# Causal attention beside a ternary MLP: a folded group's outputs finished by one product and one sum of the whole tile on VectorE in place of four small instructions, its totals picked out by a 128x4 product

## The chip, the cores and the metric

The kernel runs on one core of one Trainium2 chip. The metric is the device time of one execution in microseconds (us); the median of the runs counts. TensorE is called PE below (its weight loads PEld), VectorE DVE, ScalarE ACT, GpSimd POOL and SyncE SP, as in the profile.

## What is computed

One block over a sequence of 4096 tokens of width 512. The input is normalised (`xn`), and three terms are added. The MLP quantises its weights to three values; the attention has 16 heads of 32 columns, rotary positions and a causal mask. All inputs are float32.

```python
def _L0_attn_ref(hidden_states, w_qkv, b_qkv):
    qkv = jnp.einsum('bsd,ed->bse', hidden_states, w_qkv) + b_qkv
    ...
    q = q * cos + _rotate_half(q) * sin
    k = k * cos + _rotate_half(k) * sin
    scores = jnp.einsum('bhqd,bhkd->bhqk', q, k) / norm
    scores = jnp.where(causal, scores, mask_value)
    attn = jax.nn.softmax(scores, axis=-1)
    out = jnp.einsum('bhqk,bhkd->bhqd', attn, v)
...
x = x + _L0_attn_ref(xn, w_qkv, b_qkv) + _L0_ffn_ref(xn, w_gate_up, w_proj)
```

## The kernel before

The program is written out by hand for each engine, with semaphores between them; four blocks follow one another: `constants` (small matrices, made on POOL), `project` (normalisation, q, k, v, rotary positions, quantised weights), `mlp` (the MLP and the residual; its result goes to DRAM as `y_heads`, one tile for each head) and `attend`. A block begins when all engines have ended the one before. The change is in `attend`, which takes from about 1100 us to the end, and adds two instructions to `constants`.

`attend` goes head by head (16), and in a head over 8 groups of 512 queries in the order 7, 6, 1, 0, 5, 2, 4, 3. Group g has g + 1 quads, a quad being 512 keys against the group's 512 queries: 36 quads a head, 576 in all. For each quad PE makes four score products (`st`, L1196; on the diagonal with a mask, L1199), ACT takes their exponentials into `p` (L1328), POOL adds `p` up over the group's quads in `acc` (L1435, 1024 columns at a time, both operands in SBUF), and PE makes the value products (`pv`, L1212). The row maxima that the exponentials need are computed ahead: PE makes the scores a second time the other way round (`max_chunk`, `mx`, L1173, mask L1176), and DVE reduces each over its row (`pmax`, L1373). Both `st` and `mx` have three PSUM banks: a fourth score product waits for ACT, a fourth maximum for DVE.

In iteration n of PE's loop stand, in turn and one for one, the four scores of quad n + 1 and the four maxima of a later quad; then possibly the turning of a folded group (`turn_group`), then the value products of none, one or two quads, then possibly the folding of a group (`fold_group`, three iterations after its diagonal quad). Folding sums a group's outputs (`num`) and totals (`den`) in the PSUM bank `misc`, with the 4 tiles of 128 queries stacked on 4 times 32 partitions; ACT copies both halves to `folds` in SBUF (L1345, [128, 256]). An iteration later `turn_group` transposes both halves back into `misc` (L1258). In the iteration after that, DVE does `add_output` in three steps, each of them behind one of that iteration's first three reductions: step 0 takes the reciprocal of the totals (L1392), steps 1 and 2 finish two tiles of 32 columns each: outputs times reciprocal plus what `yh`, the head's tile of `y_heads` in SBUF, holds (L1400). After step 2 `fold_read` lets PE use `misc` again. 126 of the 128 groups are done so; the last two come in a tail with nothing beside them. `yh` goes out by DMA from SP's queue once a head is done (`out_ready`).

DVE, ACT and POOL work their queues strictly in the order written; an instruction that waits holds up all behind it.

Of the kernel before, what the change touches and what calls it, by code (L numbers as in the profile page):

```python
# [23 lines left out]
ALU = mybir.AluOpType  # L24
ACT = mybir.ActivationFunctionType
AX = mybir.AxisListType
F32 = mybir.dt.float32
# [3 lines left out]
P = 128  # L31
# [3 lines left out]
HD = D // HEADS  # L35
# [3 lines left out]
TPG = G // P  # L39
# [50 lines left out]
def constants(nc, ctx, K):  # L90
# [6 lines left out]
    K["block1"] = sb("block1", [P, P], BF16)  # L97
    K["fold"] = sb("fold", [P, HD], F32)
    K["ones_hd"] = sb("ones_hd", [P, HD], F32)
    K["const_step"] = ctx.enter_context(nc.semaphore("const_step"))  # L100
    K["const_ready"] = ctx.enter_context(nc.semaphore("const_ready"))
    drafts = ExitStack()
    with drafts:
        draft = lambda name: drafts.enter_context(nc.sbuf_tensor(name, [P, P], F32))
        upper, lower = draft("upper"), draft("lower")
        block = drafts.enter_context(nc.Block())

        @block.gpsimd
        def _(pool):
            own = Own(pool, K["const_step"])  # L110
            own.step(pool.memset(K["ident"][:, :], 0.0))
            own.step(pool.memset(upper[:, :], 0.0))
            own.step(pool.memset(lower[:, :], 0.0))
            own.step(pool.memset(K["fold"][:, :], 0.0))
            own.step(pool.memset(K["block1"][:, :], 0.0))
            own.step(pool.memset(K["block1"][0:QGROUP, 0:QGROUP], 1.0))
            own.step(pool.memset(K["block1"][QGROUP:P, QGROUP:P], 1.0))
            own.step(pool.memset(K["ones_hd"][:, :], 1.0))
            own.step(pool.affine_select(out=K["ident"][:, :], in_=K["ident"][:, :], compare_op=ALU.not_equal,
                                        fill=1.0, base=0, pattern=[[-1, P]], channel_multiplier=1))  # L120

            own.step(pool.affine_select(out=upper[:, :], in_=upper[:, :], compare_op=ALU.is_ge,
                                        fill=MASKED, base=0, pattern=[[-1, P]], channel_multiplier=1))
            own.step(pool.affine_select(out=lower[:, :], in_=lower[:, :], compare_op=ALU.is_ge,
                                        fill=MASKED, base=0, pattern=[[1, P]], channel_multiplier=-1))
            for to, frm in ((K["identr"], K["ident"]), (K["mask_q"], upper), (K["mask_k"], lower)):
                own.step(pool.tensor_copy(to[:, :], frm[:, :]))
            for a in range(P // HD):
                own.step(pool.affine_select(out=K["fold"][:, :], in_=K["fold"][:, :],
                                            compare_op=ALU.not_equal, fill=1.0, base=-HD * a,  # L130
                                            pattern=[[-1, HD]], channel_multiplier=1))
# [829 lines left out]
def attend(nc, K, S, out):  # L961
# [91 lines left out]
    with K["scope"], ctx:  # L1053
# [13 lines left out]
        lines = [sb(f"lines{b}", [MROWS * TPG, P], F32R) for b in range(GROUPS)]  # L1067
        folds = sb("folds", [P, 2 * P], F32)
        rec = sb("rec", [P, TPG], F32)

        st = [ps(f"st{b}", [P, G], F32) for b in range(BANKS)]
        mx = [ps(f"mx{b}", [P, G], F32) for b in range(BANKS)]
        pv = ps("pv", [P, G], F32)
        misc = ps("misc", [P, G], F32)
        num, den = misc[:, 0:P], misc[:, P:2 * P]
        turned = misc[:, 2 * P:].rearrange("p (k n) -> p k n", k=2)

        ones_set = sem("ones_set")
        v_loaded = [sem(f"v_loaded{b}") for b in range(2)]
# [12 lines left out]
        folded_ready = sem("folded_ready")  # L1092
        turn_done = sem("turn_done")
        out_ready = sem("out_ready")
        dve_step, pool_step = sem("a_dve_step"), sem("a_pool_step")
        pool_gate = sem("pool_gate")
        block = ctx.enter_context(nc.Block())

# [62 lines left out]
        def _(pe):  # L1161
# [92 lines left out]
            def turn_group(n):  # L1254

                pe.wait_ge(folded_ready, group(n) + 1)
                for k in range(2):
                    last = pe.transpose(turned[:, k, :], folds[:, k * P:(k + 1) * P], K["ident"][:, :])  # L1258
                last.then_inc(turn_done, 1)

            waiting = []
            for p in range(AHEAD):
# [100 lines left out]

        @block.vector
        def _(dve):
            own = Own(dve, dve_step)

            def max_chunk(p):

# [15 lines left out]
            def add_output(n, step):  # L1385

                h, k, g, _ = quads[n]
                kk = group(n)
                products, totals = (turned[:, s, :].rearrange("p (t d) -> p t d", d=HD) for s in range(2))
                if step == 0:  # L1390
                    dve.wait_ge(turn_done, kk + 1)
                    own.later(dve.reciprocal(rec[:, :], totals[:, :, 0]))  # L1392
                    return
                if step == 1:
                    own.wait()
                    if k == 0:
                        dve.wait_ge(y_loaded[h % 2], DMA * (h // 2 + 1))
                for t in (2 * step - 2, 2 * step - 1):
                    y = yh[h % 2][:, TPG * g + t, :]
                    last = dve.scalar_tensor_tensor(out=y, in0=products[:, t, :], scalar=rec[:, TPG - 1 - t:TPG - t],  # L1400
                                                    in1=y, op0=ALU.mult, op1=ALU.add)
                if step == 2:
                    last.then_inc(fold_read, 1)
                    if k == NG - 1:
                        dve.wait_ge(fold_read, kk + 1)
                        dve.sem_inc(out_ready, 1)

            for p in range(AHEAD):
                max_chunk(p)
# [108 lines left out]
```

## Time and profile before

| | |
|---|---|
| median of 3 runs | 3166.93 us (3165.9 to 3169.8) |
| profiled execution, its own time | 3169.42 us |
| its span in the profile | 3167.6 us |
| PE busy | 3067.3 us (97%), 23931 instructions |
| PE weight loads | 2155.2 us (68%) |
| DVE busy | 2006.5 us (63%), 4114 instructions |
| ACT busy | 1688.6 us (53%) |
| POOL busy | 1779.0 us (56%), 1066 instructions |
| granted clock of PE, mean | 0.983 of full speed |

The span is what the records of the profile cover; the execution's own time has some 2 us around it. Busy times are sums over the whole span. A fully busy PE is not PE at its peak: matmuls overlap, and a record lasts longer than the distance to the next.

### The profile page before, as it was taken

Reading aid. Unit: us, or ns where it says so; the run is one execution under the profiler, and the core shown is the slowest. Engines: PE = TensorE matmul, PEld = TensorE weight load, DVE = VectorE, ACT = ScalarE, POOL = GpSimd, SP = SyncE. Lnnn points to the kernel's source line nnn. Section 1 sums busy time; section 2 is a strip of 40 time slices with the busy share of each in tenths; the row PEclk is TensorE's granted clock in tenths of the full one; section 3 lists DMA queues with packets and bytes.
Section 4 is the critical chain, followed back from the end, with each engine's and each line's share of the span. In section 5 each row is a group of like instructions: output and inputs, shape, how many; then the busy total and the mean of one; then the engine's idle time right before and its main releaser. Section 6 shows DMA issues by size and latency. Waiting matters only on the chain.

```text
span 3167.6 us, 62391 instructions
## 1 busy us (share of the span) xinstructions
PE 3067.3 (97%) x23931; PEld 2155.2 (68%) x23952; DVE 2006.5 (63%) x4114; ACT 1688.6 (53%) x3501; POOL 1779.0 (56%) x1066
## 2 busy tenths in 40 slices
PE   7999699999999999999999999999999999999998
PEld 5676588888888756666666666666666666666664
DVE  6999733333333377767667677767676767766761
ACT  5666333333333236666666656656665656656665
POOL 0000022222222257877878878778778788787786
PEclk9999899999999979999999999999999999999999
DMA  6787541111111421313313223133132131231300
GB/s 241 269 292 284 231 178 50 42 34 53 53 53 53 58 36 29 46 27 44 50 21 51 38 35 47 29 41 51 25 46 43 30 47 36 35 53 27 44 10 15
DMA packets 255778, 225.44 MB, mean 71 GB/s; under 512 B 210171, under 2 KB 211195, under 8 KB 246300
## 3 DMA queue, kind: packets, MB, share of 16 engines
q1 hardware_dynamic: 255516, 221.90, 28.8%
q8 instruction: 171, 2.80, 0.4%
q14 instruction: 91, 0.75, 0.1%
HBM read 133.24 MB, written 88.08 MB: 70 GB/s over the span
## 4 chain that ended last, share of the span: by engine, by line
PE 58%; DVE 5%; ACT 1%; issue 1%; DVEq 0%
PE mx L1173 16%; PE st L1196 16%; PE pv L1212 13%; DVE pmax L1373 4%; PE misc L1235 3%; PE misc L1241 2%; PE misc L1249 2%; DVE yh L1400 1%; PE misc L1231 1%; PE misc L1224 1%; PE st L1199 1%; PE mx L1176 1%; PE misc L1258 1%; ACT p L1328 1%; PE misc L1183 0%
## 5 line engine op out<-in xcount | busy, mean ns | idle before, releaser
L1373 DVE TENSOR_REDUCE pmax<-mx 128x1 f32<-128x512 f32 (+3 forms) x2304 | 1349.6, 636 | 587.0 <-PE mx L1173 526.2
L1328 ACT ACTIVATE p<-st 128x512 f32<-128x512 f32 (+3 forms) x2304 | 1144.3, 583 | 778.0 <-PE st L1196 590.7
L1435 POOL TENSOR_TENSOR acc<-acc,p 128x1024 f32<-128x1024 f32 x544 | 1294.2, 2379 | 77.4 <-POOL acc L1435 30.7
L1173 PE MATMUL mx<-cols 96*128 96x512 f32 (+3 forms) x2304 | 940.6, 413 | 19.1 <-DVE pmax L1373 11.6
L1196 PE MATMUL st<-cols 98*128 98x512 f32 (+3 forms) x2304 | 944.1, 412 | 5.5 <-ACT p L1328 3.5
L1196 PEld LDWEIGHTS st<-cols 98*128 98x128 f32 x2304 | 438.0, 190 | 294.4 <-issue 200.2
L1173 PEld LDWEIGHTS mx<-cols 96*128 96x128 f32 x2304 | 443.2, 192 | 175.5 <-DVE pmax L1373 107.4
L1212 PE MATMUL pv<-p,vh 128*32 128x512 f32 x3584 | 441.6, 604 | 0.0
L862 PE MATMUL gu<-m_x_hi,cols 128*128 128x512 f32 x1024 | 399.5, 390 | 20.0 <-DMA cols<-w_ternary 20.0
L863 PE MATMUL gu<-m_x_lo,cols 128*128 128x512 f32 x1024 | 399.2, 390 | 0.0
L1435 POOL TENSOR_TENSOR acc<-p 128x1024 f32<-128x1024 f32 x112 | 266.6, 2380 | 177.3 <-ACT p L1328 176.6
L917 POOL COPY sqa<-sq 128x512 f32<-128x512 f32 x8 | 4.9, 612 | 631.2 <-ACT sq L903 631.2
L920 POOL TENSOR_TENSOR sqa<-sqa,sq 128x512 f32<-128x512 f32 x120 | 156.9, 1308 | 271.2 <-ACT sq L903 271.2
L937 DVE TENSOR_TENSOR hf<-sg,gu 128x512 f32<-128x512 f32 x128 | 88.0, 687 | 277.0 <-PE gu L863 235.3
L862 PEld LDWEIGHTS gu<-m_x_hi,cols 128*128 128x128 f32 x1024 | 192.9, 188 | 60.5 <-DMA m_x_lo<-xn_split 20.4
L863 PEld LDWEIGHTS gu<-m_x_lo,cols 128*128 128x128 f32 x1024 | 192.8, 188 | 40.1
L1212 PEld LDWEIGHTS pv<-p,vh 128*32 128x32 f32 x3584 | 90.6, 109 | 170.2 <-issue 127.3
L898 ACT ACTIVATE sg<-gu 128x512 f32<-128x512 f32 x128 | 76.6, 598 | 236.2 <-PE gu L863 236.1
L875 PE MATMUL pr<-pr_wt,h_hi 128*128 128x512 f32 x512 | 200.1, 391 | 0.0
L876 PE MATMUL pr<-pr_wt,h_lo 128*128 128x512 f32 x512 | 199.4, 389 | 0.0
L941 DVE TENSOR_TENSOR h_lo<-hf,h_hi 128x512 fp32r<-128x512 f32 x128 | 137.6, 1080 | 0.0
L1231 PE MATMUL misc<-p,vh 128*32 128x128 f32 x2560 | 135.3, 273 | 0.0
(121 smaller groups left out, 3428.6 us busy)
## 6 DMA issues: line engine op xcount, KB each, us to landing
cols<-qk_split SPq DMA_DIRECT2D x192, 256.0 KB, 4.8
qk_split<-e_hi SPq DMA_DIRECT2D x64, 256.0 KB, 2.5
qk_split<-e_lo SPq DMA_DIRECT2D x64, 256.0 KB, 3.2
wq<-w_mlp SPq DMA_DIRECT2D x8, 1536.0 KB, 8.1
w_ternary<-wqo SPq DMA_DIRECT2D x16, 768.0 KB, 6.2
xg<-x SPq DMA_DIRECT2D x8, 1024.0 KB, 9.6
v_tokens<-vt SPq DMA_DIRECT2D x32, 256.0 KB, 6.3
xn_split<-x_hi SPq DMA_DIRECT2D x8, 1024.0 KB, 7.0
```

Source lines behind the costliest of these rows:

```text
L862: pe.matmul(out, w, x_hi[:, k, :], start=(k == 0), stop=False)
L863: last = pe.matmul(out, w, x_lo[:, k, :], start=False, stop=(k == KT - 1))
L875: pe.matmul(pr[t % 2][:, :], h_hi[:, j, tok], w, start=(j == 0), stop=False)
L876: last = pe.matmul(pr[t % 2][:, :], h_lo[:, j, tok], w, start=False, stop=(j == HT - 1))
L920: pool.tensor_tensor(sqa[:, :], sqa[:, :], sq[j % 2][:, :], ALU.add).then_inc(sqa_step, 1)
L1173: last = pe.matmul(mx[p % BANKS][:, 0:w], qst[b][0:ROWS, q], kst[b][0:ROWS, kc * G:kc * G + w], start=True, stop=kc < g)
L1196: last = pe.matmul(bank[:, w], kst[b][0:ROWS + MROWS, kb * P:(kb + 1) * P], qst[b][0:ROWS + MROWS, g * G + w.start:(g + 1) * G], start=Tru ...
L1212: last = pe.matmul(pv[j * HD:(j + 1) * HD, :], vh[h % 2][:, TPG * q + j, :], pt[n % RING][:, j, :], start=(q == 0), stop=(q == g - 1), ski ...
L1231: last = pe.matmul(num[tile, :], vh[h % 2][:, TPG * g + j, :], p[:, j, t * P:(t + 1) * P], start=(g == 0 and j == 0), stop=(j == t), skip_ ...
L1328: act.activation(pt[n % RING][:, j, w], st[(TPG * n + j) % BANKS][:, w], ACT.Exp, scale=SCALE).then_inc(p_ready, 1)
L1373: dve.reduce_max(pmax[k % 2][:, t, kc:kc + 1], mx[p % BANKS][:, 0:w], axis=AX.X).then_inc(mx_read, 1)
L1435: own.step(pool.tensor_tensor(out, a, b, ALU.add))
```

## The change

The second transpose of `turn_group` becomes a matrix product: the totals' half of `folds` (128x128, as weights) against `pick`, a constant [128, 4] that holds a one in row 32 * (3 - t) of column t. Its result is the four columns of totals in the order of the tiles, so DVE reads a packed [128, 4]. In `add_output` step 1 is one product of the whole tile, outputs (PSUM) times reciprocals (SBUF, each repeated over 32 columns), into a new SBUF tile `ratio` [128, 128]; step 2 is one sum of `ratio` and the 128 columns of `yh`. `fold_read` is given after step 1, `out_ready` by the last sum itself. `pick` takes a memset and an affine select on POOL in `constants`.

```diff
+    K["pick"] = sb("pick", [P, TPG], F32)
...
+            own.step(pool.memset(K["pick"][:, :], 0.0))
+            own.step(pool.affine_select(out=K["pick"][:, :], in_=K["pick"][:, :], compare_op=ALU.not_equal,
+                                        fill=1.0, base=-HD * (TPG - 1), pattern=[[HD, TPG]], channel_multiplier=1))
...
+        ratio = sb("ratio", [P, TPG, HD], F32)
...
-        turned = misc[:, 2 * P:].rearrange("p (k n) -> p k n", k=2)
+        products, totals = misc[:, 2 * P:3 * P], misc[:, 3 * P:3 * P + TPG]
...
                 pe.wait_ge(folded_ready, group(n) + 1)
-                for k in range(2):
-                    last = pe.transpose(turned[:, k, :], folds[:, k * P:(k + 1) * P], K["ident"][:, :])
-                last.then_inc(turn_done, 1)
+                pe.transpose(products, folds[:, 0:P], K["ident"][:, :])
+                pe.matmul(totals, folds[:, P:2 * P], K["pick"][:, :], start=True, stop=True).then_inc(turn_done, 1)
...
-                products, totals = (turned[:, s, :].rearrange("p (t d) -> p t d", d=HD) for s in range(2))
+                per_head = lambda ap: ap.rearrange("p (t d) -> p t d", d=HD)
+                y = yh[h % 2][:, TPG * g:TPG * (g + 1), :]
                 if step == 0:
                     dve.wait_ge(turn_done, kk + 1)
-                    own.later(dve.reciprocal(rec[:, :], totals[:, :, 0]))
-                    return
-                if step == 1:
-                    own.wait()
+                    dve.reciprocal(rec[:, :], totals).then_inc(rec_ready, 1)
+                elif step == 1:
+                    dve.wait_ge(rec_ready, kk + 1)
+                    dve.tensor_tensor(ratio[:, :, :], per_head(products), rec[:, :].unsqueeze(2).broadcast_to([P, TPG, HD]),
+                                      ALU.mult).then_inc(fold_read, 1)
+                else:
                     if k == 0:
                         dve.wait_ge(y_loaded[h % 2], DMA * (h // 2 + 1))
-                for t in (2 * step - 2, 2 * step - 1):
-                    y = yh[h % 2][:, TPG * g + t, :]
-                    last = dve.scalar_tensor_tensor(out=y, in0=products[:, t, :], scalar=rec[:, TPG - 1 - t:TPG - t],
-                                                    in1=y, op0=ALU.mult, op1=ALU.add)
-                if step == 2:
-                    last.then_inc(fold_read, 1)
+                    dve.wait_ge(fold_read, kk + 1)
+                    last = dve.tensor_tensor(y, ratio[:, :, :], y, ALU.add)
                     if k == NG - 1:
-                        dve.wait_ge(fold_read, kk + 1)
-                        dve.sem_inc(out_ready, 1)
+                        last.then_inc(out_ready, 1)
```

In DVE's queue, at a group's finish in the attention stage, the kernel before has these rows (each with the semaphores that it waits for; L1373 is the reduction of a maximum):

```order
L1373 TENSOR_REDUCE pmax<-mx 128x1 [waits mx_ready] x8
L1392 RECIPROCAL rec<-misc 128x4 [waits turn_done]
L1373 TENSOR_REDUCE pmax<-mx 128x1 [waits mx_ready]
L1400 SCALAR_TENSOR_TENSOR yh<-misc,rec,yh 128x32 [waits a_dve_step]
L1400 SCALAR_TENSOR_TENSOR yh<-misc,rec,yh 128x32
L1373 TENSOR_REDUCE pmax<-mx 128x1 [waits mx_ready]
L1400 SCALAR_TENSOR_TENSOR yh<-misc,rec,yh 128x32 x2
L1373 TENSOR_REDUCE pmax<-mx 128x1 [waits fold_read,mx_ready]
```

And the changed kernel has, at such a finish (the reductions are now on L1377):

```order
L1377 TENSOR_REDUCE pmax<-mx 128x1 [waits mx_ready] x4
L1397 RECIPROCAL rec<-misc 128x4 [waits turn_done]
L1377 TENSOR_REDUCE pmax<-mx 128x1 [waits mx_ready]
L1400 TENSOR_TENSOR ratio<-misc,rec 128x128 [waits rec_ready]
L1377 TENSOR_REDUCE pmax<-mx 128x1 [waits mx_ready]
L1406 TENSOR_TENSOR yh<-ratio,yh 128x128 [waits fold_read]
```

The instructions stand at the same places between the reductions; the four of one PSUM tile and one SBUF tile have become one of each kind, and the second has only SBUF operands.

In PE's queue, the changed kernel has at a turn (scores are on L1202, maxima on L1179 and L1182):

```order
L1202 MATMUL st<-cols 128x512
L1179 MATMUL mx<-cols 128x384
L1182 MATMUL mx<-mask_q,identr 128x128
L1263 MATMUL misc<-ident,folds 128x128
L1264 MATMUL misc<-pick,folds 128x4
L1202 MATMUL st<-cols 128x512
L1179 MATMUL mx<-cols 128x512
```

Before, one row stood there, here the last one of the program:

```order
L1235 MATMUL misc<-p,ones_hd 32x128 x4
L1249 MATMUL misc<-acc,ones_hd 32x128 x8
L1258 MATMUL misc<-ident,folds 128x128 x2
```

Nothing is moved on PE; the second of the two transposes is the product with `pick`.

## Rows read from the trace of the kernel before

**Rows 1.** Busy time in the stretch of one head (us; records in brackets; PE's clock, DMA)

```profile
2056.00:2190.00 134.00, 133.01 (x1336) 87.62 (x1340) 93.71 (x201) 81.04 (x178) 107.89 (x63) 1.00 0.28 44
```

**Rows 2.** The list of waits: who waited for whom, us, times, longest

```profile
PEld mx L1173 <- DVE pmax L1373: 107.4, 335, 0.7
```

**Rows 3.** Groups of instructions: busy us, mean ns | idle before

```profile
L1400 DVE SCALAR_TENSOR_TENSOR yh<-misc,rec,yh 128x32 f32<-128x32 f32 x512 | 101.5, 240 | 0.2
...
L1258 PE MATMUL misc<-ident,folds 128*128 128x128 f32 x256 | 52.0, 284 | 2.0 <-ACT folds L1345 2.0
```

**Rows 4.** Lines L941 and L937 in the MLP: duration ns min/median/max

```profile
L941 DVE TENSOR_TENSOR h_lo<-hf,h_hi x128: 679/1135/1140, 402.1 to 1069.9; 128x512 fp32r<-128x512 f32 x128
...
L937 DVE TENSOR_TENSOR hf<-sg,gu x128: 686/687/689, 398.2 to 1068.2; 128x512 f32<-128x512 f32 x128
```

**Rows 5.** Timeline in the MLP: start us, duration us, instruction

```profile
444.93 1.29 POOL L920 TENSOR_TENSOR sqa<-sqa,sq 128x512 f32<-128x512 f32 x1 [2.33 <-ACT sq L903]
445.63 1.14 DVE L941 TENSOR_TENSOR h_lo<-hf,h_hi 128x512 fp32r<-128x512 f32 x1
```

**Rows 6.** Timeline of PE in the MLP, around L882

```profile
459.11 0.39 PE L876 MATMUL pr<-pr_wt,h_lo 128*128 128x512 f32 x1
459.34 0.94 PE L882 MATMUL pss<-ones_hd,sqa 128*128 128x1 f32 x8
460.14 0.49 PE L875 MATMUL pr<-pr_wt,h_hi 128*128 128x512 f32 x1
460.47 0.40 PE L876 MATMUL pr<-pr_wt,h_lo 128*128 128x512 f32 x1
```

**Rows 7.** Timeline of one head's group finishes: first, third, fourth, fifth, seventh, eighth

```profile
2070.07 4.83 POOL L1435 TENSOR_TENSOR acc<-acc,p 128x1024 f32<-128x1024 f32 x2
...
2071.80 1.28 DVE L1373 TENSOR_REDUCE pmax<-mx 128x1 f32<-128x512 f32 x2
2072.53 0.19 PEld L1173 LDWEIGHTS mx<-cols 96*128 96x128 f32 x1 [0.38 <-DVE pmax L1373]
...
2100.36 2.38 POOL L1435 TENSOR_TENSOR acc<-acc,p 128x1024 f32<-128x1024 f32 x1
...
2101.49 0.28 DVE L1373 TENSOR_REDUCE pmax<-mx 128x1 f32<-128x128 f32 x1
...
2103.93 1.29 DVE L1373 TENSOR_REDUCE pmax<-mx 128x1 f32<-128x512 f32 x2 [2.17 <-PE mx L1173]
...
2109.45 0.40 DVE L1400 SCALAR_TENSOR_TENSOR yh<-misc,rec,yh 128x32 f32<-128x32 f32 x2
...
2109.66 2.38 POOL L1435 TENSOR_TENSOR acc<-p 128x1024 f32<-128x1024 f32 x1 [1.90 <-ACT p L1328]
...
2125.00 4.83 POOL L1435 TENSOR_TENSOR acc<-acc,p 128x1024 f32<-128x1024 f32 x2
...
2126.21 0.68 DVE L1373 TENSOR_REDUCE pmax<-mx 128x1 f32<-128x512 f32 x1
2127.41 2.08 DVE L1373 TENSOR_REDUCE pmax<-mx 128x1 f32<-128x512 f32 x4 [0.52 <-PE mx L1173]
...
2153.11 2.40 POOL L1435 TENSOR_TENSOR acc<-p 128x1024 f32<-128x1024 f32 x1 [1.23 <-ACT p L1328]
...
2155.08 0.88 DVE L1373 TENSOR_REDUCE pmax<-mx 128x1 f32<-128x512 f32 x2
...
2167.21 4.84 POOL L1435 TENSOR_TENSOR acc<-acc,p 128x1024 f32<-128x1024 f32 x2 [0.18 <-POOL acc L1435]
...
2170.45 2.81 DVE L1373 TENSOR_REDUCE pmax<-mx 128x1 f32<-128x256 f32 x5 [0.16 <-DVE yh L1400]
```

**Rows 8.** Timeline of PE: the two transposes of a turn

```profile
2122.49 0.38 PE L1258 MATMUL misc<-ident,folds 128*128 128x128 f32 x2
```

**Rows 9.** Timeline at the start: POOL's last constants, the first transfer

```profile
5.13 1.28 POOL L129 TENSOR_SCALAR_AFFINE_SELECT fold<-fold 128x32 f32<-128x32 f32 x4
...
6.88 0.45 SPq L268 DMA_DIRECT2D xg<-x  x1
```

More of the change, by code:

```diff
@@ L1094, in attend @@
         out_ready = sem("out_ready")
-        dve_step, pool_step = sem("a_dve_step"), sem("a_pool_step")
+        rec_ready = sem("rec_ready")
+        pool_step = sem("a_pool_step")
         pool_gate = sem("pool_gate")
@@ L1365, in _ @@
         def _(dve):
-            own = Own(dve, dve_step)
             def max_chunk(p):
```

## The prediction

> **What bounds the kernel now.** I read the busy times by stretch first. In the stretch of one head of the attention stage, 134.00 us, PE is busy 133.01 us, DVE 93.71 and POOL 107.89 [rows 1]. So TensorE's queue sets the time, at full clock, and work counts if it sits in that queue or makes it wait. PE seldom waits: the list of waits has one entry of weight for the edited part, PE's weight load for the next maximum (L1173), held back by DVE's reductions 335 times, 107.4 us of the load unit's idle time [rows 2]. A maximum needs a bank that DVE has read, there are three, and PE issues a score and a maximum in under 0.5 us (each begins 0.23 behind the one before, as in [rows 6]), while a 512 wide reduction of 0.68 us keeps DVE's queue 0.60 (two take 1.28 [rows 7]). During such a burst DVE falls behind; it catches up while PE does the value products: it then idles some 2 us, as at 2103.93 [rows 7]. So in the burst DVE is at the bound, outside it DVE has slack. The group's finish (reciprocal, four L1400 instructions) stands between the reductions of just such a burst.
>
> **What the change takes from DVE.** An L1400 instruction lasts 240 ns, but two in a row last 0.40, so each holds the queue for 0.16 us; four are 0.63 us a group [rows 3, 7]. In their place stand one product and one sum of 128 columns. The trace has neither. A two-operand sum with 512 columns takes 679 ns at the least, and a reduction falls from 0.68 us at 512 columns to 0.28 at 128 [rows 4, 7], so I take 0.28 us for each, of which some 0.08 overlaps the next: 0.20 us of the queue. Bounds: 0.16, as the 32 wide one, and 0.60, as the 512 wide one. Two of them: 0.40 us in place of 0.63, a gain of 0.23 us a group, if nothing stops them. The reciprocal is the same size. The waits for the reciprocal and for the product lie across a reduction each and cost nothing: a 0.6 us reduction stands between. At the end of each head DVE no longer waits for its own last write (the 0.16 before 2170.45 [rows 7]).
>
> **What stops the sum.** The old instructions read one tile from PSUM and one from SBUF. The new product does as well (misc and rec). The new sum reads both, ratio and yh, from SBUF. How such instructions fare beside GpSimd can be read in the stage before. L937, with one operand in PSUM, takes 686 to 689 ns in all 128 cases. L941, with both in SBUF, takes 679 at the least but 1135 in the median [rows 4]. The timeline tells why: POOL's addition began at 444.93 and took 1.29, so it ended at 446.22; L941 began at 445.63 and ended at 446.77 [rows 5]. It stood 0.59 us until POOL was done and needed 0.55 from there. The Trainium skill ("SBUF — State Buffer", section "Who interferes with whom") has it as a rule: a VectorE instruction with two SBUF inputs and a GpSimd one that reads SBUF exclude each other, and the later one waits for the whole of the other. By that rule, the trace agrees; the other direction, POOL held up by DVE, no row here shows.
> In attention POOL's additions of 1024 columns take 2.4 us each and fill 107.89 of 134 us [rows 1, 7]. So the sum will stand in DVE's queue until the addition under way ends, and every reduction behind it stands too; then PE.
>
> **How long, group by group.** The pattern repeats from head to head, so I take one head, its eight groups in order. If POOL's addition ends at E, the blocked sum ends at about E + 0.14 (L941 needed 0.55 for 512 columns, 384 fewer save 0.40), and the next reduction can start 0.08 earlier: E + 0.06. The delay is that less the start N that the reduction has now [rows 7].
> - First: E 2072.46 (half of the 4.83 from 2070.07), N 2071.80: 0.72 late. PE's load is already waiting for DVE here (0.38 before 2072.53): all of it goes to PE.
> - Second and third: the third has E 2102.74, N 2101.49, 1.3 late, but DVE idles 2.17 us soon after; the second is alike. Nothing reaches PE.
> - Fourth and sixth: the sum would start 0.12 before the third small instruction of now, in the fourth at 2109.33, and POOL starts its addition later, at 2109.66; the sixth is alike. Not blocked; PE waits for DVE in both, and each gives 0.23 back.
> - Fifth: E 2127.41, N 2126.21, 1.26 late; DVE has 0.52 idle and PE's bank a further 0.2: about 0.5 reaches PE.
> - Seventh: E 2155.51, N 2155.08: 0.49, all of it to PE.
> - Eighth: E 2172.05 (2167.21 + 4.84), N 2170.45: 1.66, all of it.
> Sum: 0.72 + 0.5 + 0.49 + 1.66 - 0.46 = 2.9 us a head, 47 us for 16. But each delay of PE moves the next sum later against a POOL that works through a backlog. The eighth comes 0.5 later, so it loses some 1.2 and not 1.66; the first then falls about the end of one addition and the start of the next, anything from -0.23 to 1.9; I take 0.8, the mean over a cycle. 0.8 + 0.5 + 0.49 + 1.15 - 0.46 = 2.5 a head, **40 us**.
>
> **TensorE's part.** One transpose goes and a true fp32 product with 128 weight columns and 4 moving ones comes. Two transposes in a row take 0.38 us, one 0.28 in the mean: the second costs 0.10, or up to 0.14 in longer pairs; I take 0.12 [rows 3, 8]. The nearest row of the new product is L882, 128x128 weights against one column: each product is two instructions (8 for 4), which begin at 459.34; the next line's begin at 460.14 and 460.47, where two in a row are 0.23 apart (459.11 to 459.34) [rows 6]. So four products cost 460.47 - 459.34 - 0.23 = 0.90 us, 0.22 each. PE loses 0.10 us in each of 128 groups: **13 us**. Bounds: 0 (the loads hide behind the transpose) and 0.26 (two loads of 0.19 end to end against the 0.12). None of it is absorbed, since DVE, idle ahead of the burst, just starts later.
> The Trainium skill ("TensorE: Matmul & The Clock Gate", section "Back-to-back issue gap") sets products of up to 64 columns at about 60 cycles or 25 ns. By that the product would be 0.05 and TensorE would gain 0.07 a group, 9 us. The row of L882 shows 0.10 for each instruction, so I go by the row.
>
> **The rest.** In the constants block POOL's chain ends before anyone starts (the first transfer goes at 6.88, behind POOL's four instructions at 5.13). One affine select more is 1.28/4 = 0.3, one memset I estimate below that, 0.2 [rows 9]: **0.5 us**. In the last two groups, which run with nothing beside them, two instructions of 0.28 stand for four that take 0.16 * 3 + 0.24 = 0.72, and fold_read comes after the product instead of at the end, some 0.4 us sooner: these cancel the 0.5. Total: 40 + 13 = 53 us on a profiled execution of 3169.4 (span 3167.6), that is 3222; the median of the runs, 3166.9, is 2.5 lower. I say **3220**.
>
> **Rivals.**
> (a) The lock acts as in L941 and PE pays as above: 3185 to 3262, chance 0.72. Ends: the fewest, 1.4 us a head and 0 for TensorE, and 4.1 (first 1.9, the others unshifted) with 0.2 a group for TensorE.
> (b) The lock acts, but the sums meet POOL in its gaps or the delay lies in DVE's slack, as in the second group: only TensorE's 13 us and little more, 3172 to 3185. Chance 0.09. Against it: in six of eight groups POOL is in the midst of an addition.
> (c) Worse phases: the sums come just after POOL has begun, near 2.4 - 0.4 = 2.0 us in six groups, 12 us a head, 190 in all: 3262 to 3370. Chance 0.06.
> (d) Other side, **faster**: a 128 wide sum slips in unblocked. Then DVE gains 0.23 us in each of the five groups where PE waits for it, 1.15 a head, 18 us, and the old waits vanish. With TensorE's 13 that is 3162, and 3149 if the product costs no more than the transpose. It decides at the length of the sum: under 0.35 us in the trace is free, over 0.5 is blocked. Against it stands L941, whose median is 1135 and not 679. Chance 0.13, half of it within 0.2%.
> (e) DVE holds POOL up in turn: 0.15 us in each of a head's eight groups, 1.2 us, where POOL has 26 of 134 free [rows 1]: nothing.
>
> **How the numbers follow.** 0.2% (6 us) is about what a measurement of this kernel tells from no change. The likeliest is (a), 3220. (b) ends at 3185, (c) starts at 3262; range 3183 to 3262. Faster by over 0.2%: 0.06 from (d). Same: 0.06 from (d), 0.03 from (b), 0.09. Slower: 0.85.
>
> **What would show it.** The sum's median well over its minimum of about 0.28 us, its long cases ending 0.14 us behind one of POOL's additions; the product always about 0.28. The load unit's wait for DVE (107.4 us now) up by 40 or so. The product on `pick` as 256 instructions, about 0.10 apart. POOL's busy time unchanged. I am wrong if the sum is short everywhere, if its waits are long but PE's waits do not grow, or if PE's extra time lies at the product rather than at L1173.

## The result and the profile after

| | before | after |
|---|---|---|
| median | 3167.79 us (5 runs, 3165.9 to 3169.8) | 3262.97 us (5 runs, 3243.4 to 3269.2) |
| profiled execution, its span | 3169.42, 3167.6 | 3243.44, 3241.7 |
| PE's granted clock, mean | 0.983 | 0.972 |

The changed kernel is slower: 1.0294 times the kernel before, 95% interval 1.0261 to 1.0327. Measured again on another occasion (the last experiment) it took 3245.84 us, 1.0242 times, 1.0228 to 1.0256. The kernel before keeps within 0.15% of its median; the changed one scatters over 0.8%. The profile is of an execution at the low end, 74 us over that of before; the median lies 95 over.

From the page and the list of waits of the changed kernel, the rows that answer to [rows 2] and [rows 3] (first two groups of instructions, then two waits):

```profile
L1406 DVE TENSOR_TENSOR yh<-ratio,yh 128x128 f32<-128x128 f32 x128 | 156.6, 1224 | 0.2
...
L1218 PE MATMUL pv<-p,vh 128*32 128x512 f32 x3584 | 466.4, 634 | 0.0
```

```profile
PEld mx L1179 <- DVE pmax L1377: 137.2, 311, 2.5
...
PE mx L1179 <- DVE pmax L1377: 49.1, 35, 2.3
```

In the kernel before, the group of the value products and PE's own wait stood so:

```profile
L1212 PE MATMUL pv<-p,vh 128*32 128x512 f32 x3584 | 441.6, 604 | 0.0
...
PE mx L1173 <- DVE pmax L1373: 11.6, 61, 0.2
```

The sum alone holds DVE 156.6 us where the four small instructions held it 101.5 (and overlapped one another). The load unit's wait for DVE rose from 107.4 to 137.2 us, its longest from 0.7 to 2.5; PE itself now waits 49.1 us, in 35 waits of up to 2.3, where it waited 11.6, never over 0.2 at a time. And one group stands out that the change doesn't touch: the value products (L1212 before) have grown by 25 us with the same count. The next view says what the sum does, by minimum, median and maximum (ns), with the product above it:

```profile
L1400 DVE TENSOR_TENSOR ratio<-misc,rec x128: 276/280/292, 1191.0 to 3234.8; 128x128 f32<-128x128 f32 x128
...
L1406 DVE TENSOR_TENSOR yh<-ratio,yh x128: 278/1587/2485, 1191.8 to 3235.1; 128x128 f32<-128x128 f32 x128
```

Same width, same type, same place between reductions. The product, with one operand in PSUM, is always 0.28 us; the sum, with two in SBUF, is 0.28 or anything up to 2.5. One eighth group in the timeline, first DVE and POOL, then PE, shows the whole chain (start, duration, instruction, idle before; the same stage of another head as [rows 7]):

```profile
2200.29 0.28 DVE L1400 TENSOR_TENSOR ratio<-misc,rec 128x128 f32<-128x128 f32 x1
2200.49 0.68 DVE L1377 TENSOR_REDUCE pmax<-mx 128x1 f32<-128x512 f32 x1
2201.09 2.39 DVE L1406 TENSOR_TENSOR yh<-ratio,yh 128x128 f32<-128x128 f32 x1
2203.40 2.80 DVE L1377 TENSOR_REDUCE pmax<-mx 128x1 f32<-128x256 f32 x5
...
2198.50 4.82 POOL L1437 TENSOR_TENSOR acc<-acc,p 128x1024 f32<-128x1024 f32 x2 [0.18 <-POOL acc L1437]
...
2201.57 0.40 PE L1202 MATMUL st<-cols 98*128 98x512 f32 x1
2203.86 0.50 PE L1179 MATMUL mx<-cols 96*128 96x512 f32 x1 [1.90 <-DVE pmax L1377]
2204.20 0.59 PE L1202 MATMUL st<-cols 98*128 98x512 f32 x1
2204.59 0.67 PE L1179 MATMUL mx<-cols 96*128 96x512 f32 x1
2205.18 3.12 PE L1218 MATMUL pv<-p,vh 128*32 128x512 f32 x16
2208.23 0.50 PE L1202 MATMUL st<-cols 98*128 98x512 f32 x1
```

The second of POOL's two additions ends at 2203.32; the sum, started at 2201.09, ends at 2203.48, 0.16 later. It is the same everywhere in this trace: 83 sums took over 0.4 us, each of them had begun within an addition of POOL, and each ended 0.15 to 0.16 us after that addition. The first reduction behind it frees the bank for which PE's maximum, begun at 2203.86, stood 1.90 us. Then comes what the prediction had no term for: the sixteen value products behind it take 3.12 us. Before, at the same place in the head of [rows 7], they took 1.93:

```profile
2171.53 0.50 PE L1173 MATMUL mx<-cols 96*128 96x512 f32 x1
2171.95 1.93 PE L1212 MATMUL pv<-p,vh 128*32 128x512 f32 x16
2173.81 0.50 PE L1196 MATMUL st<-cols 98*128 98x512 f32 x1
```

The stretches round it in the changed kernel (length; busy us of PE, PEld, DVE, ACT, POOL; granted clock; DMA) give the reason:

```profile
2198.00:2201.00 3.00, 3.00 (x16) 2.05 (x12) 1.98 (x5) 2.22 (x5) 2.74 (x3) 1.00 0.27 55
2201.00:2204.00 3.00, 1.04 (x4) 0.43 (x4) 3.00 (x4) 1.43 (x3) 2.82 (x2) 1.00 0.41 87
2204.00:2208.00 4.00, 4.00 (x19) 1.04 (x19) 2.20 (x4) 0.60 (x1) 3.92 (x2) 0.57 0.30 66
```

PE was busy 1.04 of 3 us, and in the 4 us that follow its granted clock is 0.57 of full speed in the mean: most of that stretch ran at the lower of its two levels, 1.2 GHz in place of 2.4. The Trainium skill ("TensorE: Matmul & The Clock Gate", section "Part 1: The HAM clock gate") has a rule that the clock falls when the array has been idle; the trace agrees as far as the order goes: the wait, then the fall.

How regularly it falls, and what that costs, this trace tells as well. PE stood 1.43 to 2.33 us behind a held sum in 20 places, 14 in eighth groups and 6 in first ones. Round the end of 19 of these waits (from 0.6 us before it to 1.9 behind) a stretch at the lower level began. Behind one it did not, in the eighth group of the seventh head:

```profile
2073.15 2.37 DVE L1406 TENSOR_TENSOR yh<-ratio,yh 128x128 f32<-128x128 f32 x1
...
2075.91 0.50 PE L1179 MATMUL mx<-cols 96*128 96x512 f32 x1 [1.88 <-DVE pmax L1377]
...
2076.94 1.92 PE L1218 MATMUL pv<-p,vh 128*32 128x512 f32 x16
```

```profile
2073.00:2076.00 3.00, 1.05 (x4) 0.40 (x3) 3.00 (x4) 1.48 (x3) 2.80 (x2) 1.00 0.41 87
2076.00:2080.00 4.00, 4.00 (x26) 1.93 (x27) 2.57 (x5) 1.20 (x3) 3.92 (x2) 1.00 0.33 70
```

The sum and the wait are as long as above, the clock stays at 1.00, and the value products take 1.92 us as in the kernel before.

To see what each group costs I laid the two traces over one another: the distance between the first score products of successive iterations, after less before, for the iteration that turns the group, that which holds its sum, and the two that follow. Medians over the heads, us, with the mean of the four together:

```
group      turn    sum   next  next+1   mean of the sum of the four
first      0.01   0.00  -0.23   0.03    1.18  (blocked in 6 heads of 16)
second     0.11  -0.01   0.11  -0.11    0.10
third      0.11  -0.11   0.02  -0.01    0.01
fourth     0.02  -0.01  -0.23   0.00   -0.20
fifth      0.11  -0.10   0.51   0.02    0.50
sixth      0.02  -0.01  -0.22  -0.01   -0.21
seventh    0.11  -0.11   0.50   0.00    0.50
eighth     0.01   0.02   3.08   0.02    2.94
```

The column behind the sum's iteration ("next") is where the prediction put the cost. Fourth and sixth give 0.23 back, seventh and fifth lose 0.5, second and third next to nothing; the eighth loses 3.1, not 1.7. But that one eighth group behind which the clock stayed up lost 1.63 in its four iterations, and 12 others lost 3.1 to 3.3 (the first head's 4.4, with a longer stretch at the lower level; in one, the sum met no addition). So a fall of the clock costs 1.5 to 1.7 us, and the 19 falls some 30 of the 74 us: an estimate from these distances.

The first group is no mean of many phases but one of two things: -0.2 us in the ten heads where its sum took 0.28 us, 3.1 to 3.7 in the six where it was held. In ten heads the sum and an addition of POOL begin within 0.02 us of each other, and one of the two is held up by the other. In the fourth head it was POOL's addition, in the ninth the sum:

```profile
1585.55 2.52 POOL L1437 TENSOR_TENSOR acc<-acc,p 128x1024 f32<-128x1024 f32 x1
1585.55 0.28 DVE L1406 TENSOR_TENSOR yh<-ratio,yh 128x128 f32<-128x128 f32 x1
...
2231.66 2.35 POOL L1437 TENSOR_TENSOR acc<-acc,p 128x1024 f32<-128x1024 f32 x1
2231.68 2.48 DVE L1406 TENSOR_TENSOR yh<-ratio,yh 128x128 f32<-128x128 f32 x1
```

### The profile page after: what moved, and what is told of

The parts are those of the page before. It is cut to its first block, busy times and chain, and to the rows that moved or that the text cites. A ratio compares the mean times of both kernels' runs of the same rounds, so it can differ in the third digit from the quotient of the medians.

```text
span 3241.7 us, 62378 instructions
## 1 busy us (share of the span) xinstructions
PE 3100.9 (96%) x24059; PEld 2182.6 (67%) x24080; DVE 2094.1 (65%) x3858; ACT 1685.8 (52%) x3501; POOL 1780.1 (55%) x1068
## 4 chain that ended last, share of the span: by engine, by line
PE 56%; DVE 8%; ACT 1%; issue 1%
PE mx L1179 16%; PE st L1202 15%; PE pv L1218 13%; DVE pmax L1377 5%; PE misc L1241 3%; DVE yh L1406 2%; PE misc L1247 2%; PE misc L1255 2%; PE misc L1237 1%; PE st L1205 1%; PE misc L1230 1%; ACT p L1333 1%; PE mx L1182 1%; PE misc L1263 1%; PE misc L1189 0%
## 5 line engine op out<-in xcount | busy, mean ns | idle before, releaser
L1377 DVE TENSOR_REDUCE pmax<-mx 128x1 f32<-128x512 f32 (+3 forms) x2304 | 1348.5, 636 | 577.0 <-PE mx L1179 517.0
L1179 PE MATMUL mx<-cols 96*128 96x512 f32 (+3 forms) x2304 | 944.5, 415 | 60.5 <-DVE pmax L1377 49.1
L1202 PE MATMUL st<-cols 98*128 98x512 f32 (+3 forms) x2304 | 947.4, 413 | 4.4 <-ACT p L1333 3.7
L1202 PEld LDWEIGHTS st<-cols 98*128 98x128 f32 x2304 | 440.2, 191 | 305.9 <-issue 211.2
L1179 PEld LDWEIGHTS mx<-cols 96*128 96x128 f32 x2304 | 445.2, 193 | 206.2 <-DVE pmax L1377 137.2
L1218 PE MATMUL pv<-p,vh 128*32 128x512 f32 x3584 | 466.4, 634 | 0.0
L941 DVE TENSOR_TENSOR hf<-sg,gu 128x512 f32<-128x512 f32 x128 | 88.0, 687 | 276.9 <-PE gu L867 235.3
L1406 DVE TENSOR_TENSOR yh<-ratio,yh 128x128 f32<-128x128 f32 x128 | 156.6, 1224 | 0.2
L1446 POOL CAST nm<-gmax 128x4 fp32r<-128x4 f32 x128 | 24.0, 188 | 224.3 <-DVE gmax L1386 214.1
```

The costliest lines, as they stand in the source:

```text
L1179: last = pe.matmul(mx[p % BANKS][:, 0:w], qst[b][0:ROWS, q], kst[b][0:ROWS, kc * G:kc * G + w], start=True, stop=kc < g)
L1202: last = pe.matmul(bank[:, w], kst[b][0:ROWS + MROWS, kb * P:(kb + 1) * P], qst[b][0:ROWS + MROWS, g * G + w.start:(g + 1) * G], start=Tru ...
L1218: last = pe.matmul(pv[j * HD:(j + 1) * HD, :], vh[h % 2][:, TPG * q + j, :], pt[n % RING][:, j, :], start=(q == 0), stop=(q == g - 1), ski ...
L1377: dve.reduce_max(pmax[k % 2][:, t, kc:kc + 1], mx[p % BANKS][:, 0:w], axis=AX.X).then_inc(mx_read, 1)
L1406: last = dve.tensor_tensor(y, ratio[:, :, :], y, ALU.add)
```

## The experiments

**The product with `pick` alone.** The group is finished by four small instructions as before. The diff is against the kernel before; `...` stands for lines left out, here and below.

```diff
-                for k in range(2):
-                    last = pe.transpose(turned[:, k, :], folds[:, k * P:(k + 1) * P], K["ident"][:, :])
-                last.then_inc(turn_done, 1)
+                pe.transpose(turned, folds[:, 0:P], K["ident"][:, :])
+                pe.matmul(totals, folds[:, P:2 * P], K["pick"][:, :], start=True, stop=True).then_inc(turn_done, 1)
...
-                                                    scalar=rec[:, TPG - 1 - t:TPG - t],
+                                                    scalar=rec[:, t:t + 1],
```

> The totals are picked by the 128x4 product, the group is still finished by the four small instructions. First theory (the time is lost where the sum stands behind POOL's addition, and TensorE pays next to nothing because the iterations that grow by 0.11 us give it back in the next): 3168 to 3174 us, at most 0.2% above the kernel before, granted clock as before. Second theory (the price of the prediction, 0.10 us in each of 128 groups, on the path): 3180 us. Third theory (the product is what costs the 95 us): 3260 us.

Measured: 3174.80 us, ratio 1.0021 (1.0012 to 1.0030), granted clock 0.983: 6 us. That is just above the band of the first theory, half of the 13 of the second, and rules out the third. The timeline of the changed kernel shows why it is cheap: the first instruction of the product begins 0.11 us behind the transpose, as its weights are loaded beside the transpose (the two loads together run from 2135.88 to 2136.18).

```profile
2135.88 0.27 PE L1263 MATMUL misc<-ident,folds 128*128 128x128 f32 x1
2135.99 0.28 PE L1264 MATMUL misc<-pick,folds 128*128 128x4 f32 x2
2136.20 1.07 PE L1218 MATMUL pv<-p,vh 128*32 128x512 f32 x8
...
2135.88 0.30 PEld L1264 LDWEIGHTS misc<-pick,folds 128*128 128x128 f32 x2
```

From the transpose to the value products it is 0.32 us here, and 0.35 in the median of 63 such turns; with two transposes it was 0.33. Only where scores follow does a turn grow by more, from 0.16 to 0.27 us, that is by 0.11; and in the third, fifth and seventh group the table above shows the 0.11 given back in the next iteration.

**One product and one sum alone**, with two transposes. From here on the diffs are against the changed kernel.

```diff
-        products, totals = misc[:, 2 * P:3 * P], misc[:, 3 * P:3 * P + TPG]
+        turned = misc[:, 2 * P:].rearrange("p (k n) -> p k n", k=2)
+        products, totals = turned[:, 0, :], turned[:, 1, :].rearrange("p (t d) -> p t d", d=HD)[:, :, 0]
...
-                pe.transpose(products, folds[:, 0:P], K["ident"][:, :])
-                pe.matmul(totals, folds[:, P:2 * P], K["pick"][:, :], start=True, stop=True).then_inc(turn_done, 1)
+                for k in range(2):
+                    last = pe.transpose(turned[:, k, :], folds[:, k * P:(k + 1) * P], K["ident"][:, :])
+                last.then_inc(turn_done, 1)
...
-                    dve.tensor_tensor(ratio[:, :, :], per_head(products), rec[:, :].unsqueeze(2).broadcast_to([P, TPG, HD]),
+                    dve.tensor_tensor(ratio[:, :, :], per_head(products), rec[:, ::-1].unsqueeze(2).broadcast_to([P, TPG, HD]),
```

> Both halves are still transposed, the group is finished by one product and one sum on VectorE with both operands of the sum in SBUF. First theory: all of the loss is here, 3240 to 3265 us, sums of up to 2.4 us, granted clock 0.97. If TensorE's product were the cause: 3150 to 3170 us.

Measured: 3240.83 us, ratio 1.0242 (1.0220 to 1.0264), clock 0.973: 72 us over the kernel before. Nearly all of the loss is in this part, and with the 6 us of the product it makes up the 78 of the changed kernel's second measurement.

**The product written back into PSUM.** Only where the sum's first operand lies is changed, and with it the semaphores: `fold_read` now follows the sum.

```diff
-                    dve.tensor_tensor(ratio[:, :, :], per_head(products), rec[:, :].unsqueeze(2).broadcast_to([P, TPG, HD]),
-                                      ALU.mult).then_inc(fold_read, 1)
+                    dve.tensor_tensor(per_head(products), per_head(products), rec[:, :].unsqueeze(2).broadcast_to([P, TPG, HD]),
+                                      ALU.mult).then_inc(ratio_ready, 1)
...
-                    dve.wait_ge(fold_read, kk + 1)
-                    last = dve.tensor_tensor(y, ratio[:, :, :], y, ALU.add)
-                    if k == NG - 1:
-                        last.then_inc(out_ready, 1)
+                    dve.wait_ge(ratio_ready, kk + 1)
+                    dve.tensor_tensor(y, per_head(products), y, ALU.add).then_inc(fold_read, 1)
```

(SP waits for `fold_read` at 8 groups a head in place of `out_ready`.)

> As the changed kernel, but the product is written back over the outputs in PSUM, so that the sum reads one operand from PSUM and one from SBUF. Size, count and place of the instructions are the same, and so are the waits between them. First theory (two SBUF operands against POOL's reads): every sum takes about 0.28 us, the waits of L1377's readers fall below those of the kernel before, and the time is 3167 - 18 + 4, about 3153 us. Rival (the sum waits for the product before it, or a 128 wide instruction at this place is too long for the three banks): 3230 us or more, with sums that stay long.

Measured: 3153.70 us, ratio 0.9954 (0.9941 to 0.9966), clock 0.983. The sums, minimum, median, maximum:

```profile
L1404 DVE TENSOR_TENSOR yh<-misc,yh x128: 275/278/291, 1191.4 to 3146.2; 128x128 f32<-128x128 f32 x128
```

The longest is 0.29 us beside the same additions of POOL. The load unit's wait for DVE is 73.9 us, below the 107.4 of before. The first theory stands, the rival falls: neither the waits between the instructions nor their width cost anything.

**The same with two transposes.** The product in PSUM as above, and the turn, with the tiles' order that goes with it, as in the experiment before that.

```diff
-                pe.transpose(products, folds[:, 0:P], K["ident"][:, :])
-                pe.matmul(totals, folds[:, P:2 * P], K["pick"][:, :], start=True, stop=True).then_inc(turn_done, 1)
+                for k in range(2):
+                    last = pe.transpose(turned[:, k, :], folds[:, k * P:(k + 1) * P], K["ident"][:, :])
+                last.then_inc(turn_done, 1)
```

> As the one with the product in PSUM, but with two transposes as before. First theory: about 4 us below that one, 3149 us, the fastest of all. If TensorE's product costs 0.10 us a group on the path it is 13 us below it.

Measured: 3149.05 us, ratio 0.9941 (0.9928 to 0.9954), the fastest kernel of the study, 4.7 us under the one above. Laid over the trace of before, the iteration behind the sum is 0.22 to 0.24 us shorter in the first, fourth, sixth and seventh group, 0.50 in the eighth (0.23, the 0.16 of its own write, and 0.1 whose cause stays open), and unchanged in the second, third and fifth: 21 us in all. The 0.23 us that the prediction took for the unblocked pair was right.

**POOL's additions in halves.**

```diff
             def add(out, a, b):
-                own.step(pool.tensor_tensor(out, a, b, ALU.add))
+                for half in range(2):
+                    own.later(pool.tensor_tensor(out[:, half:half + 1, :], a[:, half:half + 1, :],
+                                                 b[:, half:half + 1, :], ALU.add))
+                own.wait()
```

> The changed kernel with each of POOL's additions of 1024 columns split into two of 512, issued one behind the other. If the sum waits for the whole instruction that POOL has under way, whatever remains of it, the longest sum falls from 2.4 us to about 1.3, PE's longest wait from 2.3 to about 1.2, the low clock stretches go, and the time falls to 3180 to 3205 us. Rival (the sum waits for a pause in POOL's stream, or for POOL to have served its queue): the sums stay up to 2.4 us and the time stays at 3240 us or more.

Measured: 3174.79 us, ratio 1.0017 (1.0008 to 1.0026), clock 0.983: below the range that I gave. The sums, POOL's additions, and PE's wait:

```profile
L1406 DVE TENSOR_TENSOR yh<-ratio,yh x128: 279/636/1386, 1191.7 to 3166.9; 128x128 f32<-128x128 f32 x128
```

```profile
L1438 POOL TENSOR_TENSOR acc<-acc,p 128x512 f32<-128x512 f32 x1088 | 1374.5, 1284 | 64.8 <-POOL acc L1438 29.3 <-ACT p L1333 14.2
```

```profile
PE mx L1179 <- DVE pmax L1377: 17.3, 36, 1.0
```

The longest sum is one of POOL's instructions and 0.1 us, 1.39 where an addition is 1.28; with the long additions it was 2.49 against 2.38. So the sum gets its turn between two of POOL's instructions even when the next is waiting: of the 79 sums over 0.4 us, 64 ended after the next half had already begun. Halves are not free (POOL's busy time rises by 96 us, which nothing waits for that shows in the time), but the longest wait is halved and no low clock is left in the stage's middle. One group got dearer: the seventh costs 0.65 us in place of 0.5, its sum 1.15 in place of 1.01.

**Filling PE's wait.** 24 products of 120 columns, read by nobody, stand in PE's queue where it waits behind the eighth group, in 15 of the 16 heads (the last head's eighth group is in the tail).

```diff
+    FILLS, FILL_COLS = 24, 120
...
+            def fill():
+
+                for _ in range(FILLS):
+                    pe.matmul(misc[:, 3 * P + TPG:3 * P + TPG + FILL_COLS], K["identr"][:, :], K["mask_q"][:, 0:FILL_COLS],
+                              start=True, stop=True, skip_group_check=True)
...
+                    if j == 2 and n - 2 in turn_in and quads[turn_in[n - 2]][1] == NG - 1:
+                        fill()
                     if j < len(ahead):
                         max_chunk(ahead[j])
```

> The changed kernel with 24 products of 120 columns (about 1.4 us of work whose result nobody reads, into unused columns of misc) put into TensorE's queue at the place where TensorE stands behind the eighth group's blocked sum, once a head. Theory of the clock (standing there for about 2 us drops TensorE's clock to 1.2 GHz for the value products that follow, which doubles their time): the added work fits into the wait and costs nothing, the clock stays at 2.4 GHz in that stretch, the value products take 1.9 us again instead of 3.1, and the kernel gets faster by 15 to 28 us, to about 3240 us or below, with a granted clock of 0.98. Rival (the clock or the slow value products have another cause, or the wait is all there is to it): no faster than the changed kernel, or slower by up to 16 times 1.4 = 22 us.

Measured: 3216.30 us, ratio 1.0149 (1.0133 to 1.0164), clock 0.981. More work, and 30 to 47 us faster than the changed kernel in its two measurements. The sums in the eighth groups are as long as ever, and the same place reads:

```profile
2193.10 2.79 PE L1270 MATMUL misc<-mask_q,identr 128*128 128x120 f32 x24
2195.72 0.45 PE L1180 MATMUL mx<-cols 96*128 96x512 f32 x1
...
2196.56 1.92 PE L1219 MATMUL pv<-p,vh 128*32 128x512 f32 x16
```

```profile
2192.00:2195.00 3.00, 2.94 (x22) 2.41 (x22) 3.00 (x3) 1.72 (x4) 2.74 (x3) 1.00 0.45 93
2195.00:2199.00 4.00, 4.00 (x30) 2.12 (x30) 2.50 (x5) 0.60 (x1) 3.92 (x2) 1.00 0.35 66
```

```profile
L1219 PE MATMUL pv<-p,vh 128*32 128x512 f32 x3584 | 443.5, 606 | 0.0
```

PE busy 2.94 of 3 us, then clock 1.00, the value products 1.92 us, and all of them together 443.5 us: back at the 441.6 of before. The clock theory holds: with the wait filled, every eighth group loses 2.0 us, none 3.1. Its gain of 1 us a head is what remains of the 1.5 that the clock had cost, as the filling runs over the wait by some 0.4 (2.0 against the 1.63 of the group whose clock had stayed up). That is half of the 30 us. The other half, again 1 us a head, came from the first group, whose sum was held in two heads and not in six; nothing here shows that the clock had to do with that, it can be the matter of 0.02 us described above.

**The same filling where PE has no such wait**, in the fastest kernel (the filling waits for `fold_read` first).

> The same 24 filling products at the same place in the kernel whose products stay in PSUM, with two transposes, where TensorE does not stand for long. They fit into no wait here: 16 times 1.4, about 20 us on top of 3149, so 3165 to 3173 us. If the filling work itself made the kernel faster in some other way than by keeping the clock, it would be faster than 3149.

Measured: 3187.40 us, ratio 1.0062 (1.0049 to 1.0076): 38 us above the 3149 of the kernel without it, not 20. Each filling product costs 0.11 us (38 / 15 / 24), not the 0.06 that I had assumed. So the filling makes nothing faster by itself; in the changed kernel some 2 of its 2.5 us a head lay in the wait.

**Only the eighth group's sum in PSUM.**

```diff
-                    dve.tensor_tensor(ratio[:, :, :], per_head(products), rec[:, :].unsqueeze(2).broadcast_to([P, TPG, HD]),
-                                      ALU.mult).then_inc(fold_read, 1)
+                    to, done = (per_head(products), ratio_ready) if k == NG - 1 else (ratio[:, :, :], fold_read)
+                    dve.tensor_tensor(to, per_head(products), rec[:, :].unsqueeze(2).broadcast_to([P, TPG, HD]),
+                                      ALU.mult).then_inc(done, 1)
...
                     if k == NG - 1:
-                        last.then_inc(out_ready, 1)
+                        dve.wait_ge(ratio_ready, h + 1)
+                        dve.tensor_tensor(y, per_head(products), y, ALU.add).then_inc(fold_read, 1)
+                    else:
+                        dve.wait_ge(fold_read, kk + 1)
+                        dve.tensor_tensor(y, ratio[:, :, :], y, ALU.add)
```

> The changed kernel, but in the eighth group of each head alone the product is written back into PSUM, so that this one sum is not held by POOL. If the eighth group's wait of about 2.3 us and the clock that it drops (3 us a head together) make most of the loss, and the first group's sum is mostly blocked because that delay moves it against POOL: 3180 to 3195 us, clock 0.98, and the first group's sums short. If the loss is spread over all groups alike, an eighth of it goes: about 3250 us.

Measured: 3209.98 us, ratio 1.0133 (1.0117 to 1.0148), clock 0.978: between the two, a miss. In the traces the eighth group is at -0.46 us a head, as expected, but the first is at +2.0 where it was at 1.2 to 1.4: its sum was blocked in all heads but the first (0.48 to 1.9 us), against six or seven of 16 in the changed kernel. The delay of the eighth group had pushed the next head's first sum to the very start of one of POOL's additions, where in most heads it was not the one held; without that delay it stands within an addition, as [rows 7] showed it, and is held. What I had the wrong way round is the sign of that shift.

This trace also prices the clock once more, in one kernel and one group. PE stood 1.39 to 1.74 us behind 13 of these first sums. Where a stretch at the lower level followed, in nine heads, the group cost 2.55 to 2.99 us; where none did, in four, 1.10 to 1.44.

**The changed kernel again.**

> The changed kernel once more, beside the others on one chip. 3240 to 3270 us, with more low clock stretches and more long sums in the first groups of the heads the longer it takes.

Measured: 3245.84 us (3241.6 to 3249.2), ratio 1.0242 (1.0228 to 1.0256). Its profile (of an execution of 3249.2 us) also has 84 sums over 0.35 us, and value products of 469.7 us. First groups were blocked in seven heads, five of them the same as before. Each first group that falls the other way costs 3.3 to 3.9 us more, so seven of them would make the 26 us between 3243 and 3269. The spread of this kernel may well come from there, but no trace of an execution at the upper end shows it.

## Why the prediction was right, and where it was not

- **Bound, and the mechanism:** right. The sum stands behind POOL's addition, the maxima behind the sum, PE behind the maxima. The 0.14 us that the prediction put between the end of POOL's addition and that of the sum were 0.15 to 0.16 in all 83 cases. Moving one operand to PSUM removes all of it, and splitting POOL's additions cuts it.
- **Which groups pay:** right for six of eight to 0.1 us: nothing in the second and third, 0.23 back in the fourth and sixth, 0.5 in the fifth and seventh.
- **The eighth group:** the step "it loses some 1.2 and not 1.66" failed. The unshifted reading was the better one: the sum took 2.36 to 2.41 us in 14 heads, and the one group whose clock stayed up lost 1.63 us. As I read it, POOL waits for the group maximum from DVE (0.72 us for L1382, up to 2156.22, in the head of [rows 7]) shortly after the seventh sum, so it is delayed along with DVE and the two keep their distance; in the heads where I could lay the traces over one another the addition that holds the eighth sum starts 0.09 to 0.15 us before it, and was 0.21 before the same place in the old kernel. I had let POOL run on through a backlog.
- **The clock:** missing altogether. Waits of 1.4 to 2.3 us in PE were followed by a stretch at the lower clock in 19 of 20 cases. Each cost 1.5 to 1.7 us, some 30 of the 74 in the profiled execution; the value products alone grew by 25 us in sum, and PE's mean clock fell from 0.983 to 0.972. With it the eighth group costs 3.1 us.
- **The first group:** the prediction saw that its sum would fall about the end of one addition and the start of the next, and took 0.8 us a head as a mean over phases. It was -0.2 or 3.1 to 3.7, and 1.2 in the mean, of which the clock had some 0.6 (6 falls of 1.5 in 16 heads). The 0.6 that remains is near the 0.8 taken, but that is partly luck, as the number of held heads hangs on 0.02 us.
- **TensorE:** 13 us were 4 to 6. Two steps were off. The row L882 is a stream of such products, each load behind another load; behind a transpose the first load is hidden, and the turn grows by 0.02 us where value products follow and by 0.11 only where scores do. And "None of it is absorbed" failed in the third, fifth and seventh group, which give the 0.11 back.
- **DVE holding POOL up:** rival (e) reckoned 0.15 us a group without a row for it, and put nothing into the sum. It happens, at 0.13 us: in the eight heads where the first sum began at most 0.02 us behind the start of POOL's addition and took its 0.28 all the same, that addition took 2.51 to 2.52 us in place of 2.38. No wait in the trace shows that this cost time.
- **Constants:** the first transfer starts at 7.40 in place of 6.88, the 0.5 us reckoned.
- **The total:** forecast 3220, between 3183 and 3262; measured 3263, one above the upper end, and, again, 3246. The direction was right, the size 53 against 78 to 95. In the profiled execution the two terms that fell short, some 30 us of clock and 8 for the eighth group (0.5 in 15 heads), outweigh the 8 too much for TensorE, the 4 too much for the first group without its clock, and one eighth sum that met no addition. That (a) still reaches so far is luck: its upper end holds 26 us for TensorE, of which 4 to 6 came, and that room took in a clock that had no term.

## What to carry to other kernels

Price a VectorE instruction not only by count and width but, when GpSimd works beside it, by where its operands lie: here the same sum took 0.28 us or up to 2.49. If GpSimd is busy with operands in SBUF, keep one operand of a two-operand VectorE instruction in PSUM, here by writing an intermediate back in place (19 us gained over the kernel before, with two transposes, rather than 78 to 95 lost), or at least keep GpSimd's instructions short. And when a wait moves onto TensorE, price what follows it at both clock levels: here a wait of 2 us mostly cost another 1.5 in products that had nothing to do with it.

## What the runs showed of the hardware that I had not expected

- A sum blocked by POOL gets through between two of POOL's instructions, even where the second begins at once (the halves): the longest took one addition and 0.1 us (2.49 against 2.38, 1.39 against 1.28), never two.
- POOL can be held up in turn, and which of the two is held can be a matter of 0.02 us. POOL's longest addition was 2.52 us in the changed kernel against 2.41 before, and 8 of 656 took over 2.42. These 8 are the additions at whose start, at most 0.02 us behind, a first group's sum began and was not held; POOL then paid 0.13 us, where a sum held from there pays 2.2:

```profile
L1437 POOL TENSOR_TENSOR acc<-acc,p x544: 2346/2377/2522, 1150.6 to 3228.4; 128x1024 f32<-128x1024 f32 x182
```

- Writing the product to PSUM rather than SBUF costs VectorE 0.01 us (289 ns against 280 in the mean).
- TensorE's clock can fall behind a wait of 1.4 to 2.3 us in an otherwise full queue (19 of 20 times in the changed kernel, 9 of 13 with the eighth group in PSUM), and each fall cost about 1.5 us.
- Work that nobody needs can make a kernel faster, if it stands where TensorE would otherwise wait and lose its clock: 24 products a head, 2.5 us of work, went with 30 us less, half of it in the groups that were filled.
